# A graph layer with residual and layer norm: the rectifier moves behind the leaky step, in place in PSUM

**Trace summary.** The page is one execution under the profiler, slowest core; times in us unless marked ns, Lnnn a source line. Parts: engine busy times, 40 slices in busy tenths (PEclk is TensorE's granted clock), DMA queues, the critical chain, the costliest instruction groups (busy, mean ns, idle before and its releaser), DMA issues.

```text
span 1825.8 us, 16475 instructions
## 1 busy us (share of the span) xinstructions
PE 1116.0 (61%) x4312; PEld 724.1 (40%) x4312; DVE 814.0 (45%) x1763; ACT 692.6 (38%) x1685; POOL 985.0 (54%) x986
## 2 busy tenths in 40 slices
PE   2666666311011299999877877787778201279994
PEld 1333333100000166666555554555555100156663
DVE  3222322000010177777766655666666100067774
ACT  1222323100000166665554544554445100057664
POOL 6666665777777200001766665666666776613424
PEclk8767776655555555555887887878887555575555
DMA  6877886212122155557454544455444311025662
GB/s 180 275 240 258 275 261 189 74 44 69 52 64 61 40 181 173 173 174 210 113 147 125 145 121 108 114 146 148 126 117 116 106 39 35 31 87 183 186 192 74
DMA packets 106083, 248.88 MB, mean 136 GB/s; under 512 B 26656, under 2 KB 27552, under 8 KB 105992
## 3 DMA queue, kind: packets, MB, share of 16 engines
q1 hardware_dynamic: 67432, 161.21, 29.6%
q0 software_dynamic: 31360, 48.23, 11.1%
q10 hardware_dynamic: 7200, 38.40, 5.5%
HBM read 141.94 MB, written 105.80 MB: 136 GB/s over the span
## 4 chain that ended last, share of the span: by engine, by line
PE 36%; another core or an unknown queue 36%; issue 13%; ACT 9%; DVE 4%; POOL 0%; ACTq 0%; DVEq 0%; POOLq 0%; SPq 0%
PE ps_z L427 11%; PE ps L417 11%; PE ps_m L407 4%; ACT yo L567 3%; PE ps_t L403 2%; PE ps_r L407 2%; ACT nat L629 2%; PE ps_n L475 1%; PE ps_r L513 1%; PE ps_n L476 1%; PE ps_r L515 1%; DVE yo L736 1%; DVE stat L747 1%; ACT c1t L541 1%
## 5 line engine op out<-in xcount | busy, mean ns | idle before, releaser
L427 PEld LDWEIGHTS ps_z<-wr,c1t 97*128 97x128 f32 x1568 | 319.6, 287 | 308.6 <-issue 174.0
L427 PE MATMUL ps_z<-wr,c1t 97*128 97x96 f32 x1568 | 317.7, 368 | 174.4 <-DVE c1t L729 96.5
L239 POOL DMA_INDIRECT g_src<-agg_table,src_i x196 | 216.5, 1104 | 313.7 <-PE ps_t L403 253.6
L417 PE MATMUL ps<-xtb,wr 97*96 97x512 f32 x392 | 318.1, 906 | 8.6 <-issue 8.6
L249 POOL DMA_INDIRECT out<-nat,end_i x196 | 201.4, 1028 | 200.5 <-POOLq L285 130.9
L239 POOL DMA_INDIRECT g_dst<-in_x,own_i x196 | 187.8, 958 | 150.0 <-DVE nat L818 89.0
L694 DVE TENSOR_TENSOR_SCAN mx<-mask,mx,ps_m 96x512 f32<-96x512 f32 x96 | 122.1, 1272 | 299.4 <-remote 179.0
L239 POOL DMA_INDIRECT g_src<-in_x,src_i x196 | 187.2, 955 | 106.4 <-issue 53.6
L567 ACT ACTIVATE yo<-yo,shift,rstd 128x96 f32<-128x96 f32 x654 | 243.8, 457 | 0.5 <-DVE shift L710 0.5
L407 PE MATMUL ps_m<-xe,wm 128*96 128x512 f32 x196 | 151.6, 865 | 129.7 <-issue 99.6
L249 POOL DMA_INDIRECT agg_table<-nat,end_i x196 | 191.4, 977 | 60.2 <-issue 59.5
(11 more groups left out here) (58 smaller groups left out, 1328.5 us busy)
## 6 DMA issues: line engine op xcount, KB each, us to landing
xtb<-in_xt SPq DMA_DIRECT2D x98, 384.0 KB
agg_table<-zero ACTq DMA_DIRECT2D x50, 750.0 KB
xn<-in_x SPq DMA_DIRECT2D x97, 384.0 KB
out<-yo SPq DMA_DIRECT2D x97, 384.0 KB
mask<-mask_row SPq DMA_DIRECT2D x98, 192.0 KB
root_keep<-rt SPq DMA_DIRECT2D x49, 192.0 KB
rt<-root_keep SPq DMA_DIRECT2D x49, 192.0 KB
xe<-in_eat SPq DMA_DIRECT2D x98, 64.0 KB
```

The lines of the kernel that those rows point to most:

```text
L239: nc.gpsimd.indirect_dma_start(out=where[:, k, row(r)], out_offset=None, in_=rows, in_offset=bass.IndirectOffsetOnAxis(ap=index[:, t:t + 1 ...
L417: nc.tensor.matmul(ps_1[0:D, h, :], wr1[:, :], xtb[:, k, half(h)], start=True, stop=True).then_inc(d_1, 1)
L427: last = nc.tensor.matmul(ps_z[:, h, row(j)], c1t[:, q % 2, cols(h * HJ + j)], wr2[:, :], start=True, stop=True)
```

**Old kernel.**

| what | value |
|---|---|
| time, median of 3 runs | 1816.05 us (1808.70 to 1823.38) |
| profiled execution | 1827.94 us, span 1825.8 us |
| PE busy / share of the span | 1116.0 us / 61% |
| DVE, ACT, POOL busy | 814.0, 692.6, 985.0 us |
| 600 to 850 us (dense steps alone): PE, DVE, ACT busy, PE clock | 220.78, 169.60, 145.55 us, 0.50 |
| 850 to 1395 us (layer 2 of the edges): the same | 424.18, 354.73, 276.20 us, 0.82 |
| 1395 to 1650 us (output scatter begins): the same | 85.02, 63.71, 54.15 us, 0.61 |
| 1650 to 1826 us (dense steps alone): the same | 150.81, 120.89, 106.43 us, 0.50 |
| DVE sum `yo<-yo,xn` 128x768 | x98, mean 945 ns |
| DVE edge leaky step and edge sum, 128x384 each | x49, mean 557 and 559 ns |

**Reference program.**

```python
def conv(x, src, dst, edge_attr, W_msg, W_edge, W_root, b):
    msg = x[src] @ W_msg + edge_attr @ W_edge
    agg = segment_max(msg, dst, num_segments=100000)
    agg = where(isneginf(agg), 0.0, agg)
    return agg + x @ W_root + b

c1 = leaky_relu(conv(x, ..., W1_msg, W1_edge, W1_root, b1))    # slope 0.01
c2 = leaky_relu(conv(c1, ..., W2_msg, W2_edge, W2_root, b2))
out = layernorm(x + c2)
```

**Modification.** For the dense rows, the leaky step of DVE (0.01 z + x, into xn) now comes first and waits for PE alone. ACT rectifies z behind it and writes 0.99 relu(z) back into ps_z. DVE adds ps_z and xn into yo, half by half, in place of one sum over 768 elements in SBUF. That sum is placed in its half behind c1 of the next group, and PE may write the bank again only when it is done. For the edge rows the order of the engines is kept; DVE's leaky step writes into PSUM (ps_n) instead of g_dst, and its sum reads that.

```diff
 load_pair (SP):
-                    sp.wait_ge(d_y, q - XR + 1)
+                    sp.wait_ge(d_y, 2 * (q - XR) + 2)
 layer2 (PE):
-                    pe.wait_ge(d_u, 2 * (q - 1) + h + 1)
+                    pe.wait_ge(d_y, 2 * (q - 1) + h + 1)
 sums_back (PE):
-                    pe.wait_ge(e_u, c)
+                    pe.wait_ge(e_y, c)
 dense_r (ACT):
-                act.wait_ge(d_2, 2 * q + h + 1)
-                if q >= YR and h == 0:
-                    act.wait_ge(o_st[q % YR], 16 * (q // YR))
-                nc.scalar.activation(yo[:, q % YR, halfrow(h)], ps_z[:, h, 0:HJ * D],
+                act.wait_ge(d_u, 2 * q + h + 1)
+                nc.scalar.activation(ps_z[:, h, 0:HJ * D], ps_z[:, h, 0:HJ * D],
                                      ACT.Relu, scale=1.0 - SLOPE).then_inc(d_r, 1)
 dense_u (DVE):
-                dve.wait_ge(d_r, 2 * q + h + 1)
+                dve.wait_ge(d_2, 2 * q + h + 1)
 dense_y (DVE):
-            def dense_y(q):
-                dve.wait_ge(d_u, 2 * q + 2)
-                t = yo[:, q % YR, :]
-                V.tensor_tensor(t, t, xn[:, q % XR, :], ALU.add).then_inc(d_y, 1)
+            def dense_y(q, h):
+                dve.wait_ge(d_r, 2 * q + h + 1)
+                if q >= YR and h == 0:
+                    dve.wait_ge(o_st[q % YR], 16 * (q // YR))
+                V.tensor_tensor(yo[:, q % YR, halfrow(h)], ps_z[:, h, 0:HJ * D], xn[:, q % XR, halfrow(h)],
+                                ALU.add).then_inc(d_y, 1)
 dense_stats (DVE):
-                dve.wait_ge(d_y, q + 1)
+                dve.wait_ge(d_y, 2 * q + 2)
 order of DVE's queue:
                     dense_u(d - 1, 0)
                     dense_c1(d, 0)
+                    dense_y(d - 1, 0)
                     ...
                     dense_u(d - 1, 1)
                     dense_c1(d, 1)
+                    dense_y(d - 1, 1)
                     ...
-                    dense_y(d - 1)
                     dense_stats(d - 1)
                     dense_norm(d - 2)
 edge_y (DVE):
-                u = g_dst[:, c % RD, :]
-                V.scalar_tensor_tensor(out=u, in0=ps_n[:, 0:TPC * D], scalar=SLOPE, in1=u,
+                u = ps_n[:, 0:TPC * D]
+                V.scalar_tensor_tensor(out=u, in0=u, scalar=SLOPE, in1=g_dst[:, c % RD, :],
                                        op0=ALU.mult, op1=ALU.add).then_inc(e_u, 1)
-                V.tensor_tensor(t, t, u.rearrange("p (r d) -> p r d", r=TPC), ALU.add).then_inc(e_y, 1)
+                V.tensor_tensor(t, u.rearrange("p (r d) -> p r d", r=TPC), t, ALU.add).then_inc(e_y, 1)
```

**Forecast.** Where dense steps run alone, the serial chain of VectorE with ScalarE was to replace TensorE as the bound. From 1816 us, +41 us there and +28 us in the mixed stage gave 1885 us, range 1845 to 1930.

**After the run.** The kernel now needs 4.1% more time.

The changed kernel takes 1896.26 us (median of 10 runs, 1885.52 to 1909.08), the kernel before 1821.85 us (median of 10 runs): a ratio of 1.0408, 95% interval 1.0367 to 1.0450. It is slower by 4.1%, about 74 us. The profiled execution has a span of 1897.8 us, against 1825.8 us.

The account below looks back on a forecast made before the run.

Parts of the forecast that it names:

- The serial chain of a half, about 2.7 us: Dense steps, each half: leaky step, rectifier, 0.01 copy, c1 and sum run serially on VectorE and ScalarE, about 2.7 us.
- A step of 7.4 to 7.5 us against 6.72 us, +41 us: Dense steps alone, middle and end: VectorE with ScalarE needs 7.4 to 7.5 us against 6.72; +41 us in all.
- The mixed stage, +28 us: 850 to 1395 us, 33 dense steps among edge chunks: VectorE waits 2.2 us a step, edge rectifier comes later; +28 us.
- The hold of the bank costs nothing: Dense steps: the longer hold of the PSUM bank, by itself, fits into a step.
- The edge part costs nothing: Edge rows: the change swaps operands at equal sizes, so it costs nothing.
- The way to the other side, 1798 us: Serial chain fits TensorE's 6.72 us, middle keeps half of 36.9 us saved: 1798 us; chance of over 1% faster 0.05.

**Why the prediction was right, and where it was off.**

The main cause of the measured +4.1% is the exchange of order on two in-order queues. The rectifier on ACT now waits for the leaky step on DVE; behind the rectifier on ACT stands the 0.01 copy (0.01 times the first product of the next row group); and c1, the next instruction of DVE, needs that copy. DVE so waits 1.04 us in each half, and where dense steps run alone a step takes 7.283 us instead of 6.720 us. With the order exchanged alone in the kernel before, the ratio was 1.0311 and the step 7.231 us. With the copy put ahead of the rectifier in the changed kernel, the step was 6.720 us again and the ratio 1.0129. The rest is the last sum of a row group (0.99 relu(z) and xn), moved behind c1 of the next group and split into halves: alone in the kernel before it gave 1.0103. The Trainium skill, "PSUM — Partial Sum Buffer", section "Engine vs sequencer instructions", says that the queues of ScalarE, VectorE and GpSimd are strict FIFO. By that rule the copy can't pass the waiting rectifier, and the trace agrees: the copy starts 0.39 us behind it in the halves where dense steps run alone.

Point by point:

- **The time.** The forecast was 1885 us (1845 to 1930); it was 1896.26 us. It started from 1816 us (three runs), where ten runs gave 1821.85 us, so 6 of the 11 us lie in the start. The increase was forecast at 69 us and measured at 74 us, with errors in both directions among its terms.
- **The serial chain of a half, about 2.7 us.** Right: 2.66 us from one leaky step to the next.
- **A step of 7.4 to 7.5 us against 6.72 us, +41 us.** The mechanism was right, the size a little high: 7.283 us. The terms themselves add up to less than was charged: 2.68 us a half twice, and the 1.90 us of statistics, normalization and scale, make 7.26 us, which is 0.54 us more than 6.72 us. The forecast rounded them up to 7.4 to 7.5 us and charged 0.75 us a step; that is the mis-sized part. The trace has 5.42 us for the two halves, and 2.43 us from the start of the last sum to the next leaky step, so 1.86 us beyond the sum. The two parts with dense steps alone lost 18.1 and 19.2 us, 37 us together. Of the last, 0.563 us over 22 steps makes 12.4 us, and 5.9 us came in the three steps in which the stage changes (9.28, 9.08 and 7.63 us instead of 7.40, 7.53 and 5.13 us).
- **The mixed stage, +28 us.** This term was too small, and its account had a gap. Measured were 38.4 us from the first chunk to the 44th, and 34.7 us from the first to the last. The forecast counted only the wait for the copy, and idle time of that size is there: VectorE stood idle for 48.8 us ahead of c1 over the 47 halves from 900 to 1380 us, 1.04 us each (5.8 us over 51 before). It took the move of the split sums ahead of the edge work on DVE as free, and that failed: the sum moved alone, in the old order and without the longer hold, took 1.0103 of the time before. The order exchanged alone lengthened this stage by 14 us in its trace, and by some 26 us as estimated from its median time; the sum moved (with the hold) by 16 us. So 28 us for the copy's wait was about right or twice too much, which the runs don't settle; in the second case it was luck that the term came near. The whole ratios add up: 3.1% and 1.0% against 4.1%.
- **The hold of the bank costs nothing.** Right: with the sum moved, the ratio was 1.0103 with the hold and 1.0103 without it. TensorE's wait of 0.23 us a step for the sum, which the trace of the change shows, vanished once the copy went first, although TensorE still waited for the sum.
- **The edge part costs nothing.** Right: alone it measured 1.0013, interval 0.9980 to 1.0045.
- **The way to the other side, 1798 us.** It needed a serial chain that fits into 6.72 us. It does not fit: two halves and what follows them took 7.283 us, DVE's waits of 2.08 us among them.

What stays open is how the moved and split sums come to cost the mixed stage 16 to 24 us (556.3 and 564.3 us in two kernels, against 540.5 us), since DVE's busy time grew by less than 3 us in all. Putting the copy first in the changed kernel did not bring it back either: three chunks with two dense steps still took 40.0 us, where the kernel before took 38.0 us. The traces show a lead, told in the last section: counts of TensorE that arrive late and together were twice as many in these kernels.

**What to carry to other kernels.**

When a producer and a consumer swap places across two in-order engines, look at what stands behind the one that now waits: the loss was not in the pair itself but in the copy queued behind it, and the exchange of two lines on ScalarE took back 2.8 of the 4.1%. A chain of waits that runs through an engine at the pace of the whole does not make that engine the cause; a step in which the first product of the engine that sets the pace lengthens may be the echo of a late partner. Where two streams of work share the queues, even moving an operation of 0.5 us within a queue wants a run of its own.

**What the runs showed of the hardware.**

- A sum with one operand in PSUM took 544 ns for 128x384 in the changed kernel, and 545 ns with both in SBUF in a kernel with the sum moved. The rectifier took 475 ns into PSUM and 479 ns into SBUF. Where these operands lay made no difference to speak of.
- In the mixed stage, counts from TensorE came late, in both kernels. The timeline of the changed kernel, TensorE then ScalarE:

```profile
1078.74 0.39 PE L476 MATMUL ps_n<-ident,mx 96*128 96x96 f32 x2
1078.96 0.60 PE L403 MATMUL ps_t<-ident,g_dst 128*96 128x128 f32 x4
1079.40 1.03 PE L427 MATMUL ps_z<-wr,c1t 97*128 97x96 f32 x8
1080.27 1.02 PE L417 MATMUL ps<-xtb,wr 97*96 97x512 f32 x2
1081.13 1.02 PE L407 MATMUL ps_m<-xe,wm 128*96 128x512 f32 x2
```

```profile
1085.37 0.49 ACT L612 ACTIVATE nat<-ps_n 128x384 f32<-128x384 f32 x1 [5.55 <-remote]
```

And the last gather that POOL issued before it:

```profile
1082.90 0.94 POOL L239 DMA_INDIRECT g_src<-agg_table,src_i  x1 [0.30 <-issue]
```

The edge rectifier (L612) waits only for the product L476, which by the records ended at 1079.13 us, and starts at 1085.37 us. In the semaphore records the counts of five groups of products (L476, L403, L427, L417, L407) all arrive between 1085.34 and 1085.58 us. Such bunches (three or more of TensorE's counts within 0.3 us) came in all the kernels. Between 860 and 1400 us there were 15 in the kernel before, 19 with the edge part alone, 26 with the order exchanged alone, 28 in the changed kernel, 30 with the copy first, and 32 in each of the two kernels with the sum moved. None of them fell into a stretch in which POOL issued its gathers one behind the other; in the changed kernel each came 1.2 to 2.7 us after the last gather issue (here 1.5 us after 1083.84 us). So the late counts go with POOL's issuing and with the longer mixed stage; that they cause it was not tested. The ends of matmuls are modelled in this profile, so either the products truly ran late or only their counts did; no run here tells which.
